# Tile 0 gathers all 32 fields, and the last two tiles keep an unpacked dot layout

### What is the reference?

```python
e = jnp.stack([tbl_0[ids[:, 0]], ..., tbl_31[ids[:, 31]]], axis=1)   # 2048 x 32 x 256
dots = jnp.einsum('bnd,bmd->bnm', e, e)
z = dots[:, iu, ju]                                                # iu, ju = triu_indices(32, k=1)
h = jnp.concatenate([z, dense_ctx], axis=1)                        # 2048 x 512
h = jnp.maximum(h @ W_top1 + b_top1, 0.0)
h = jnp.maximum(h @ W_top2 + b_top2, 0.0)
y = h @ W_top3
```

### Which lines change?

Tile 0 gathers all 32 fields (32 gathers), so that no field of tile 0 is picked; the picks of tile 1 are spread over tile 0's pairs. The bounds on when tile 0's Gram may start are dropped. Tiles 14 and 15 copy their dots unpacked into `wide` (8 blocks), without `low` and its 15 DMAs, and their first layer takes 8 passes with its own weights. The last tile's Gram lags its pairs by 2, not 3, and its first layer runs in one column range. The first layer of tile 14 stands at pairs 9 to 12 of tile 15, its second at pair 13.

```diff
+FIRST_SPANS = [(s0, f0, P // FG, FG) for s0 in range(0, P, P // FG) for f0 in range(0, NF, FG)]
+NGF = len(FIRST_SPANS)
...
 LAST_UNITS = [(0, 1), (2,), (3,)]
+LAST_LAG = 2
 HOT_LEAD = 3
-FIRST_PICK_AT = [2, 4, 6, 9, 11]
-SPLIT_AT = [0, 2, 4, 6, 9]
+SPLIT_AT = [0, 3, 6, 9, 12]
+FIRST_PICK_AT = [3, 6, 9, 12, 15]
 PICK_AT = [4, 6, 8, 10, 12]
 LAYER1_AT = {0: [0], 1: [1], 2: [2, 3]}
 LAYER2_AT = 5
 LAYER3_AT = 7
-EARLY_LAYER1_AT = {9: [0], 10: [1], 11: [2, 3]}
+PLAIN_LAYER1_AT = [9, 10, 11, 12]
+PLAIN_LAYER2_AT = 13
...
-    NG = NT * NGT
-    NQ = NG // PAIR
+    NG = NGF + (NT - 1) * NGT
+    NQ = -(-NG // PAIR)
...
-        for t in range(max(0, PAIR * q // NGT - 1), min(NT, PAIR * q // NGT + 1)):
+        for t in {tile_of(gathers_of(min(p, NQ - 1))[0]) for p in (q - LAG - 2, q) if p >= 0}:
             for s in range(STEPS):
-                at = last_pair(t, s) + LAG
-                if t == 0:
-                    at = max(at, FIRST_PICK_AT[-1] + 1 + s // 2)
+                at = last_pair(t, s) + (LAG if t < LAST else LAST_LAG)
                 for k, groups in enumerate(SHARES):
-                    if min(at + (0 if t == 0 else k), NQ) == q:
+                    if min(at + (k if t < LAST else 0), NQ) == q:
                         due.append((t, s, groups))
...
-        if t == 0:
-            return [(u, FIRST_PICK_AT.index(i)) for u in range(2) if i in FIRST_PICK_AT]
-        return [(t + 1, PICK_AT.index(i))] if t + 1 < NT and i in PICK_AT else []
+        at = PICK_AT if t else FIRST_PICK_AT
+        return [(t + 1, at.index(i))] if t + 1 < NT and i in at else []
...
-        wide = sb("wide", [P, NJ, P])
+        wide = sb("wide", [P, 2, NJP, P])
...
-        w1_last_sb = flat_parts[:, 0:2 * NJ * H1].rearrange("p (j n) -> p j n", j=2 * NJ)
+        w1_last_sb = flat_parts[:, 0:NJP * H1].rearrange("p (j n) -> p j n", j=NJP)
...
             here = slice(SS * steps[0] + q, SS * (steps[-1] + 1), 4)
+            if plain(t):
+                for jj in range(P // Q):
+                    lo = 1 if jj == 0 else 0
+                    last = copy(wide[Q * jj:Q * jj + Q, t % 2, lo:NJP, here], src[:, NJP * jj + lo:NJP * jj + NJP, :])
+                return last
             for jj in range(P // Q):
                 j0 = HALF + NJ * jj
-                last = copy(dots[Q * jj:Q * jj + Q, t % 2, :, here], src[:, j0:j0 + NJ, :])
-            if t < LAST:
-                own = Q * (t % 2)
-                return copy(low[own:own + HALF, :, here], src[0:HALF, 0:HALF, :])
-            for jj in range(P // Q):
-                last = copy(wide[Q * jj:Q * jj + HALF, :, here], src[0:HALF, NJ * jj:NJ * jj + NJ, :])
-            return last
+                copy(dots[Q * jj:Q * jj + Q, t % 2, :, here], src[:, j0:j0 + NJ, :])
+            own = Q * (t % 2)
+            return copy(low[own:own + HALF, :, here], src[0:HALF, 0:HALF, :])
...
-            sp.dma_start(ids[:, 0:NGT], idx[:, 0:NGT]).then_inc(first_ids_loaded, 16)
-            sp.dma_start(want[:, 0, :, :], picked_ids[0:1, :].broadcast_to([P, K * P])).then_inc(want_loaded[0], 16)
-            sp.dma_start(ids[:, NGT:], idx[:, NGT:]).then_inc(ids_loaded, 16)
+            sp.dma_start(ids[:, 0:NGF], idx[:, 0:NGF]).then_inc(first_ids_loaded, 16)
+            sp.dma_start(ids[:, NGF:], idx[:, NGF:]).then_inc(ids_loaded, 16)
...
-            sp.dma_start(wide[HALF:Q, 0, :], dense_t[:, LAST * P:B]).then_inc(last_loaded, 16)
-            for t in range(LAST):
+            sp.dma_start(wide[0:DENSE, :, 0, :],
+                         dense_t[:, (NT - 2) * P:B].rearrange("d (t s) -> d t s", s=P)).then_inc(last_loaded, 16)
+            for t in range(NT - 2):
                 if t + 2 < NT:
-                    sp.wait_ge(hot_made, picks_until(t))
+                    if t > 0:
+                        sp.wait_ge(hot_made, picks_until(t))
                     sp.dma_start(want[:, t % 2, :, :],
                                  picked_ids[t + 2:t + 3, :].broadcast_to([P, K * P])).then_inc(want_loaded[t % 2], 16)
                 if t >= 2:
                     sp.wait_ge(y_copied, t - 1)
                     sp.dma_start(out_row[:, (t - 2) * P:(t - 1) * P], y[:, t % 2, :]).then_inc(out_stored[t % 2], 16)
-                if t == LAST - 1:
-                    sp.wait_ge(picked_out, len(pick_order))
-                    sp.dma_start(w1_last_sb, w1_last).then_inc(last_loaded, 16)
                 sp.wait_ge(dots_low, unit_number(t + 1, 0))
                 sp.wait_ge(dots_high, unit_number(t + 1, 0))
                 own = Q * (t % 2)
...
                     sp.dma_start(dots[Q * jj + HALF + c + 1:Q * jj + Q, t % 2, j, :],
                                  low[own + c + 1:own + HALF, c, :]).then_inc(packed[t % 2], 16)
                 sp.dma_start(dots[HALF:Q, t % 2, 0, :], dense_t[:, t * P:(t + 1) * P]).then_inc(packed[t % 2], 16)
-            for t in range(NT - 3, NT):
+            sp.wait_ge(picked_out, len(pick_order))
+            sp.dma_start(w1_last_sb, w1_last).then_inc(last_loaded, 16)
+            for t in range(NT - 4, NT):
...
-                    if s == 0:
+                    if s == 0 and t > 0:
...
-                if t == 0:
+                if t == 1:
...
-            def last_layer1(samples):
-                for b in range(KH):
-                    for j in range(2 * NJ):
-                        x = wide[:, j - NJ, samples] if j >= NJ else dots[:, LAST % 2, j, samples]
-                        last = nc.tensor.matmul(mlp_ps[:, b, samples], w1_last_sb[:, j, b * P:(b + 1) * P], x,
-                                                start=(j == 0), stop=(j == 2 * NJ - 1))
-                last.then_inc(layer1_done, KH)
+            def plain_layer1(t, b):
+                if b == 0:
+                    pe.wait_ge(dots_low, unit_number(t, len(units_of(t))))
+                    pe.wait_ge(dots_high, unit_number(t, len(units_of(t))))
+                    pe.wait_ge(last_loaded, 32)
+                    pe.wait_ge(y_copied, t)
+                for j in range(NJP):
+                    last = nc.tensor.matmul(mlp_ps[:, b, :], w1_last_sb[:, j, b * P:(b + 1) * P], wide[:, t % 2, j, :],
+                                            start=(j == 0), stop=(j == NJP - 1))
+                last.then_inc(layer1_done, 1)
...
-                    if t == LAST:
-                        for b in EARLY_LAYER1_AT.get(i, []):
-                            layer1(t - 1, b)
-            layer2(LAST - 1)
-            for t, s, groups in shares_due(NQ):
-                if s < STEPS - 1:
-                    multiply(t, s, groups)
+                    if t == LAST and i in PLAIN_LAYER1_AT:
+                        plain_layer1(t - 1, PLAIN_LAYER1_AT.index(i))
+                    if t == LAST and i == PLAIN_LAYER2_AT:
+                        layer2(t - 1)
             layer3(LAST - 1)
-            for t, s, groups in shares_due(NQ):
-                if s == STEPS - 1:
-                    multiply(t, s, groups)
-            pe.wait_ge(y_copied, LAST)
-            pe.wait_ge(last_loaded, 32)
-            pe.wait_ge(dots_low, unit_number(LAST, 2))
-            pe.wait_ge(dots_high, unit_number(LAST, 2))
-            last_layer1(slice(0, P - SS))
-            pe.wait_ge(dots_low, unit_number(LAST, 3))
-            pe.wait_ge(dots_high, unit_number(LAST, 3))
-            last_layer1(slice(P - SS, P))
+            for due in shares_due(NQ):
+                multiply(*due)
+            for b in range(KH):
+                plain_layer1(LAST, b)
             layer2(LAST)
             layer3(LAST)
...
             for unit in units_done(NQ - 2):
                 copy_dots(*unit, 1)
-            for unit in units_done(NQ - 1):
-                copy_dots(*unit, 0)
-                copy_dots(*unit, 1)
-            for unit in units_done(NQ):
-                if unit == (LAST, len(LAST_UNITS) - 1):
-                    copy_y(LAST - 1)
+            for unit in units_done(NQ - 1) + units_done(NQ):
                 copy_dots(*unit, 0)
                 copy_dots(*unit, 1)
             copy_y(LAST)
...
+                    if t == LAST and i == PLAIN_LAYER1_AT[-1]:
+                        relu1(t - 1)
+            relu2(LAST - 1)
             for unit in units_done(NQ - 2):
                 copy_dots(*unit, 3)
-            for unit in units_done(NQ - 1):
-                copy_dots(*unit, 2)
-                copy_dots(*unit, 3)
-            relu1(LAST - 1)
-            relu2(LAST - 1)
-            for unit in units_done(NQ):
+            for unit in units_done(NQ - 1) + units_done(NQ):
                 copy_dots(*unit, 2)
                 copy_dots(*unit, 3)
...
-    w1_e = np.zeros((P // Q, Q, 2, NJ, h1), w1.dtype)
-    w1_e[hi % HALF // NJ, lo, np.where(hi < HALF, 1, 0), hi % NJ] = w1[:iu.size]
-    w1_e[0, HALF:, 1, 0] = w1[iu.size:]
+    w1_p = np.zeros((P // Q, Q, NJP, h1), w1.dtype)
+    w1_p[hi // NJP, lo, hi % NJP] = w1[:iu.size]
+    w1_p[0, :HALF, 0] = w1[iu.size:]
```

(100 more changed lines are left out.)

### What does the profiler show before the change?

The page is one execution under the profiler, slowest core; times in us unless marked ns, Lnnn a source line. Parts: engine busy times, 40 slices in busy tenths (PEclk is TensorE's granted clock), DMA queues, the critical chain, the costliest instruction groups (busy, mean ns, idle before and its releaser), DMA issues.

```text
span 663.2 us, 30533 instructions
## 1 busy us (share of the span) xinstructions
PE 572.5 (86%) x13824; PEld 528.4 (80%) x13824; DVE 315.0 (47%) x683; ACT 286.2 (43%) x761; POOL 455.3 (69%) x439
## 2 busy tenths in 40 slices
PE   1666789999999988999899999989999899974587
PEld 1656778899898888889788988889889888863587
DVE  3765274646473545454454545455444545323340
ACT  2544164535363435544443536244444444334441
POOL 6764467777777777777777777777777777776000
PEclk9877889999999999999999999999999999978886
DMA  6655224343433334343434343433334343363000
GB/s 182 209 168 184 68 75 102 100 112 99 111 107 109 101 96 117 104 113 101 110 106 119 90 120 101 108 100 103 115 106 112 96 115 107 102 231 101 3 2 0
DMA packets 30881, 71.43 MB, mean 108 GB/s; under 512 B 10649, under 2 KB 15394, under 8 KB 30498
## 3 DMA queue, kind: packets, MB, share of 16 engines
q0 software_dynamic: 20736, 56.65, 30.3%
q1 hardware_dynamic: 9874, 12.83, 6.7%
q10 hardware_dynamic: 144, 0.01, 0.0%
HBM read 68.53 MB, written 0.01 MB: 103 GB/s over the span
## 4 chain that ended last, share of the span: by engine, by line
PE 80%; issue 6%; DVE 6%; DMA 3%; ACT 2%; SPq 2%; POOL 1%; DVEq 0%; ACTq 0%
PE pick_ps L353 32%; PE tr_ps L315 15%; PE gram_ps L336 15%; PE mlp_ps L368 9%; PE mlp_ps L384 5%; PE mlp_ps L376 2%; DMA emb<-tables,rows 2%; DVE rest L466 2%; SPq L278 2%; PE mlp_ps L391 1%; DVE hot L454 1%; DVE parts L468 1%; POOL emb L301 1%; DVE xt L221 1%; ACT parts L542 1%
## 5 line engine op out<-in xcount | busy, mean ns | idle before, releaser
L301 POOL DMA_INDIRECT emb<-tables,rows x432 | 454.5, 1052 | 153.9 <-issue 124.3
L353 PE MATMUL pick_ps<-hot,parts 128*128 128x128 bf16 x3840 | 239.0, 224 | 24.5 <-ACT xt L536 14.6
L353 PEld LDWEIGHTS pick_ps<-hot,parts 128*128 128x128 bf16 x3840 | 226.9, 100 | 30.2 <-issue 24.9
L221 DVE COPY xt<-tr_ps 128x256 f32<-128x256 f32 x216 | 86.2, 450 | 263.9 <-PE tr_ps L315 259.5
L315 PE MATMUL tr_ps<-ident,emb 128*128 128x128 f32 x864 | 133.4, 282 | 34.3 <-issue 21.1
L221 ACT COPY xt<-tr_ps 128x256 f32<-128x256 f32 x216 | 84.7, 464 | 133.1 <-PE tr_ps L315 130.8
L315 PEld LDWEIGHTS tr_ps<-ident,emb 128*128 128x128 f32 x864 | 97.1, 144 | 40.9 <-issue 36.0
L536 ACT COPY xt<-pick_ps 128x256 f32<-128x256 f32 x80 | 49.5, 618 | 180.5 <-PE pick_ps L353 155.0
L336 PEld LDWEIGHTS gram_ps<-xt 128*32 128x32 f32 x8192 | 96.4, 111 | 36.6 <-issue 32.4
L336 PE MATMUL gram_ps<-xt 128*32 128x32 f32 x8192 | 117.4, 201 | 8.4 <-issue 6.5
L454 DVE TENSOR_TENSOR hot<-want,row_of 128x1024 bf16<-128x1024 uint16 x80 | 97.2, 1218 | 39.7 <-PE pick_ps L353 29.8
(11 more groups left out here) (23 smaller groups left out, 108.4 us busy)
## 6 DMA issues: line engine op xcount, KB each, us to landing
emb<-tables,rows POOLq DMA_INDIRECT x432
stage<-picked SPq DMA_DIRECT2D x10, 512.0 KB, 3.9
want<-picked_ids SPq DMA_DIRECT2D x16, 160.0 KB, 3.8
parts<-w_last SPq DMA_DIRECT2D x1, 2048.0 KB
w_sb<-w SPq DMA_DIRECT2D x1, 1024.0 KB
w_sb<-w SPq DMA_DIRECT2D x1, 512.0 KB
out<-y SPq DMA_DIRECT2D x16, 0.5 KB
dots<-low SPq DMA_DIRECT2D x15, 7.5 KB
```

The costliest lines, as they stand in the source:

```text
L221: last = copy(xt[:, :, b0:b0 + ns, f0:f0 + nf], src)
L301: nc.gpsimd.indirect_dma_start(out=emb[:, g % RING, :], out_offset=None, in_=tables, in_offset=bass.IndirectOffsetOnAxis(ap=rows[:, g:g + ...
L353: last = nc.tensor.matmul(pick_ps[:, h, :], parts[:, i, f, v, h * P:(h + 1) * P], hot[:, n % 2, v, :], start=(v == 0 and i == 0), stop=(v ...
```

### How long did it take before?

| | before |
|---|---|
| median of 3 runs | 659.33 us (658.95 to 660.52) |
| profiled execution, own time | 665.16 us |
| its span | 663.2 us |
| TensorE (PE) matmul busy | 572.5 us, 86% |
| VectorE (DVE) busy | 315.0 us, 47% |
| ScalarE (ACT) busy | 286.2 us, 43% |
| GpSimd (POOL) busy, of it the gathers | 455.3 us, 69% (454.5 us, 1052 ns each) |
| pick matmuls on TensorE | 239.0 us, 3840 of them |
| 15 copies `low` to `dots` per tile | 0.5 to 1.2 us each on the queue of SyncE (SPq) |

### What did the forecast say?

The prediction took loading to bound the start and an almost always busy TensorE the middle, with the change acting at both ends. It summed 659.3 - 25 - 19 = 615 us, range 602 to 631.

### What happened to the run time?

The edit saved 6.2% of the run time.

| | before | after |
|---|---|---|
| median of 4 runs | 659.92 us (658.95 to 661.09) | 619.38 us (616.92 to 620.36) |
| ratio | | 0.938 (0.935 to 0.941) |
| span of the profiled execution | 663.2 us | 617.5 us |
| TensorE matmul busy | 572.5 us | 548.6 us |
| gathers, first and last start | 3.3, 609.0 us | 3.3, 587.7 us |

The time fell by 40.5 us. The two profiled spans differ by 45.7 us, because the profiled execution of before lay some 5 us above its median; sizes read from the two traces are to be taken with that. They split as 21.3 us up to the last gather's start (609.0 - 587.7) and 24.4 us behind it (54.2 - 29.8).

The account below looks back on a forecast made before the run.

Parts of the forecast that it names:

- 25 us at the start: Start: tile 1 reaches its pair 4 at 68 us instead of 92.96 us, 25 us earlier.
- no change in the middle: Middle: TensorE is almost always busy and keeps its work, so the length stays.
- 19 us at the end: End: packing wait gone, shorter last first layer, tile 14's layer doubled, final gathers perhaps late; net 19 us.
- tile 1's pair 4 at 68 us: Start: loading 12.3 MB at 201 GB/s takes 61 us; with some waiting, this point comes at 68 us.
- the picks of tile 0 held the start: Start: picks of tile 0 or 1 wait for table splits, and VectorE's next work queues behind; some 12 us a round.
- the one-hots made three pairs ahead: Start: with one-hots made this early, splits no longer queue behind picks; no separate size given.
- The wait for the 15 packing DMAs: End: TensorE's wait at tile 14's first layer, 603.2 to 616.7 us, goes; 13.5 us won.
- The last first layer: End: 128 matmuls in 16.18 us become one pass of 64 at the same rate, 8.1 us.
- The doubled first layer of tile 14: End: tile 14's first layer doubles to 64 matmuls, costing 4 us back.
- The 2 MB load of the unpacked weights: End, in the not-faster case: it slows gathers, which replace the packing wait; about 662 us, chance of slower 0.03.

Follow-up runs that it names:

- tile 0's part alone: The changed kernel with the old end put back: packed tile 14, two column ranges in tile 15, lag 3; 646.67 us, ratio to before 0.986.
- the end's part alone: The kernel before, with tiles 14 and 15 unpacked, lag 2 and one pass in the last tile; 639.66 us, ratio to before 0.979.

### Why was the prediction right, and the step that missed?

The forecast was 615 us, from 25 us at the start, no change in the middle and 19 us at the end; the measured time is 619.38 us, 40.5 us less than before. That the total is right is partly luck. In the two traces the start gave 29.6 us, the middle took back 8.3 us and the end gave 24.4 us, 45.7 us in all: a loss in the middle that was not foreseen stood against two gains that were put too small.

**Main cause.** Up to the last gather, the kernel is set by the issue of its gathers on GpSimd: 0.95 us each by the median (1.04 us by the mean) and a gap of 0.3 us, one after the other, in some 585 of its 617.5 us. Before, that stream stood still for 22.0 us in the first 90 us, because TensorE, held by tile 0's and tile 1's picks, had not yet freed the ring of 20 gathers. Without picks in tile 0 no such stop is left, and the last gather starts 21.3 us earlier in the trace (609.0 to 587.7 us). Five gathers more at 1.25 us cost 6.2 us of that, and about as much came back because the single gather took less: 437 of them kept GpSimd busy for 452.5 us, 432 before for 454.5 us (a sum that scatters by 9 us between kernels with the same gathers). Behind the last gather, the end shrank from 54.2 to 29.8 us. With tile 0's part alone the kernel took 646.67 us, with the end's part alone 639.66 us, so on top of the other part the start's is worth 20.3 us and the end's 27.3 us. Counted from the kernel before, which took 654.53 us beside these (652.77 to 659.91 us), they are worth 7.9 and 14.9 us.

**The step that missed: "The middle keeps its work, so its length should stay", a middle bound by TensorE.** The middle grew. Tile 1's pair 4 came at 63.4 us instead of 93.0 us, 29.6 us earlier, but the last gather only 21.3 us earlier; between the two lie 516 us before and 524 us after. TensorE, behind the gathers after the slow start, had been catching up before: when tile 1's pair 4 came, 50 gathers had been started and 36 transposed. In the changed kernel, with 45 started and 42 transposed at that point, it is at the gathers' pace from the start. The third layers of the tower show it. Kernel before, chain (start us, us, what), tiles 1, 2 and 11:

```profile
168.77 0.64 PE mlp_ps L391 x4
202.53 0.67 PE mlp_ps L391 x4
...
528.98 0.64 PE mlp_ps L391 x4
```

Kernel after, the same tiles:

```profile
145.30 0.64 PE mlp_ps L414 x4
181.50 0.64 PE mlp_ps L414 x4
...
509.46 0.64 PE mlp_ps L414 x4
```

The lead is 23.5, 21.0 and 19.5 us; for tile 0 it was 27 us (135.8 to 108.8). That TensorE does not set this stretch was shown by taking work from it: with two of the three bf16 parts of the picks left out from tile 2 on, TensorE was busy 84 us less and the kernel took 620.06 us, the same. And with tile 8 gathering all 32 fields, five picks fewer and five gathers more, it took 622.01 us, 2.6 us more and not 12 us less. A TensorE that is busy 94% of the middle (439.9 of 466 us) was thus not the engine that set its pace; GpSimd with 77% was, since the gap after each gather is not counted as busy (360.8 us of issue in those 466, and some 0.3 us more for each of 346 gathers).

**Start: the sign right, the reasons half right.** The forecast put tile 1's pair 4 at 68 us, bounded by loading at 201 GB/s; it came at 63.4 us, while 235 GB/s were moved from 20 to 40 us. What bounded it last was again the gathers' issue: GpSimd issued the 42nd gather, which this pair needs, from 58.18 to 59.67 us with no stop before it, and TensorE stood idle for 3.38 us until 60.42 us. That the picks of tile 0 held the start is borne out: with the five picks kept and only the end changed, GpSimd still waited 27.3 us for TensorE, against 5.2 us in the full change. That the one-hots made three pairs ahead mattered is not: with one pair ahead the time was 619.93 us.

**End: the sources right, the size too small.** The forecast's terms, 13.5 and 8.1 us won and 4 us paid, add up to 17.6 us, not to the 19 us that it wrote; the trace gives 24.4 us. The wait for the 15 packing DMAs is gone as forecast, but the 13.5 us were the length of the DMAs' chain; TensorE had other work until 605.9 us and stood still for less (kernel before, waits of TensorE):

```profile
PE mlp_ps L368 <- DMA dots<-dense_t: 11.1, 1, 11.1
```

The last first layer took 7.43 us where 8.1 us were forecast from 16.18 us; with this layer alone put back into two column ranges, the kernel took 626.58 us, 7.2 us more. The doubled first layer of tile 14 took 7.56 us in four groups of 1.79 to 2.00 us; all four lie in the chain that ended last, so the 4 us forecast for it were paid at least in part. The 2 MB load of the unpacked weights did hold gathers up: from 560 to 570 us 310 GB/s were moved, and TensorE waited 5.3 us for a gather. The kernel before had the like (4.7 us until 590.4 us), so this is no part of the difference.

Not foreseen: TensorE ran the last layers at full clock, where before the clock fell to half within the long pass. The second layer of the last tile took 3.80 us and now 2.07 us, the third 1.24 us and now 0.72 us. Windows of the kernel before and then after (busy time of TensorE, its weight loads, VectorE, ScalarE and GpSimd, each with its count; granted clock, DMA share, GB/s):

```profile
650.00:663.00 13.00, 9.35 (x44) 8.63 (x43) 0.28 (x1) 1.77 (x6) 0.00 (x0) 0.53 0.00 0
```

```profile
610.00:617.00 7.00, 3.66 (x29) 3.09 (x27) 0.28 (x1) 1.77 (x6) 0.00 (x0) 1.00 0.00 0
```

This goes with the two column ranges: when they alone were put back, the clock fell within the pass (1.00, then 0.63), and the two layers took 3.80 and 1.24 us again. In all five traces with one pass they took 2.07 and 0.72 us, in all three with two ranges 3.79 to 3.80 us and 1.24 us. One pass is no safeguard for the pass itself: it took 7.43 us in three of the five and 9.05 us in two.

Left over at the end: in the changed kernel the last Gram started only at 599.77 us, behind tile 14's second and third layer, though the last copy to `xt` that it needs was done at 595.81 us. No run moved these layers.

### What carries over to other kernels?

Where one engine only issues work, its busy share is no measure of whether it sets the pace: look whether its instructions follow one another with the same short gap and nobody releases them, and count the long waits by themselves. A lead won at the start is worth only what the stream that sets the pace has gained (here 21.3 us and not 29.6 us), so read it there and not on the busiest engine. Work behind the last piece of that stream counts in full, and a layer split into column ranges to start early can cost more than it hides (here 7.2 us).

### What did the runs show of the hardware that was not expected?

The gathers' issue, mostly 0.95 us, is stretched by VectorE's one-hot (`tensor_tensor` on two SBUF inputs, 1.2 us). Timeline of VectorE, kernel after:

```profile
532.34 1.22 DVE L467 TENSOR_TENSOR hot<-want,row_of 128x1024 bf16<-128x1024 uint16 x1
...
539.38 1.22 DVE L467 TENSOR_TENSOR hot<-want,row_of 128x1024 bf16<-128x1024 uint16 x1
```

and of GpSimd in the same stretch:

```profile
531.45 0.94 POOL L321 DMA_INDIRECT emb<-tables,rows  x1 [0.30 <-issue]
532.69 1.68 POOL L321 DMA_INDIRECT emb<-tables,rows  x1 [0.30 <-issue]
...
539.68 1.74 POOL L321 DMA_INDIRECT emb<-tables,rows  x1 [0.30 <-issue]
```

Both long gathers start while a one-hot runs, and end 0.81 us after it (533.56 to 534.37, 540.60 to 541.41). So it is in the whole trace: each of the 52 gathers that started under a one-hot with more than 0.25 us of it left ended 0.81 to 0.82 us after it. With the gathers setting the pace, such a one-hot costs up to 1.2 us, here 0.7 to 0.8 us, and how often it catches one changes from run to run: in the five kernels with the same 437 gathers and 75 one-hots, the gathers took 447.6 us in all where the last one started at 582.8 us, and 456.6 us where it started at 591.7 us. Five one-hots fewer are also a likely part of why five gathers more in tile 8 cost 2.6 and not 6.5 us, but no run took one-hots away by themselves.

The Trainium skill, SBUF — State Buffer, sections Who interferes with whom and Summary: rules for kernel authors, says that a VectorE instruction with two SBUF inputs contends with a GpSimd instruction that reads SBUF, and that the second to issue blocks until the first is done. The trace agrees for the gathers, which read their row numbers from SBUF: 1.68 and 1.74 us against 0.94 us.
